# The prologue moved into the attention's block, with the first batch's projections in a row and its first head group prepared by halves

### What is the reference?

```python
mod = (silu(c) @ wmod).reshape(4, 6, 1, 256)            # sa, ca, ga, sb, cb, gb for each batch
ga = sign(ga) * maximum(abs(ga), 0.25)                  # the same for gb
h = layernorm(x) * (1 + ca) + sa                        # x: 4 batches x 1024 tokens x 256
q, k, v = top4_of_16(h @ wq.T), top4_of_16(h @ wk.T), top4_of_16(h @ wv.T)   # by magnitude, 16 heads of 16
s = q @ k.T / 4, causal; only the 64 largest scores of a row stay
x = x + ga * (softmax(s) @ v) @ wo.T
h = layernorm(x) * (1 + cb) + sb
x = x + gb * moe(h)                                     # 8 experts, each takes its 512 best tokens
```

### Which lines change?

The separate first block is gone. Its loads, constants and modulation run inside the attention's block, on tiles that alias `p_buf` and `o_t`, which are not yet in use. x of batch 0 is loaded straight into `xr`, in two halves, the first right behind c. Only the modulation columns that the first norm needs (`first_mod`, 4 of 12 column blocks) come ahead of the first projection; the others (`other_mod`) come after the projections, and the rows (`mod_as_rows`, `finish_mod`) inside group 0. ScalarE instead of VectorE copies the turned weights. Both halves of batch 0 have their own modulated tile, odd tiles have a second set of `y_` buffers, and keys and queries of group 0 are prepared for tokens 0 to 511 and 512 to 1023 apart. What is left out of `finish_mod`'s neighbours (`silu`, `take_c`, `take_first_mod`) and of the query halves is the arithmetic of before on a part of its tile.

```diff
-        pro = ExitStack()
...
-        with nc.Block() as blk:
-            @blk.sync
-            def _(sp):
...
-        pro.close()
+        s_const, s_cload, s_mload, s_wload = sem("s_const"), sem("s_cload"), sem("s_mload"), [sem(f"s_wload{i}") for i in range(3)]
+        s_ld, s_tab, s_mload2 = sem("s_ld"), sem("s_tab"), sem("s_mload2")
...
+        wmod_sb = flat_p[:, 4096:4096 + KD * 6 * D].rearrange("p (k m) -> p k m", k=KD)
+        w_nat = flat_p[:, 0:3 * KD * D].rearrange("p (w k c) -> p w k c", w=3, k=KD)
+        y_abs2 = flat_p[:, 1536:2304].rearrange("p (j d) -> p j d", d=HD)
+        h_t2 = flat_p[:, 3072:3072 + KD * 512].rearrange("p (k t) -> p k t", k=KD)
+        y_val2 = flat_p[:, 2304:3072].rearrange("p (j d) -> p j d", d=HD)
+        c_sb, c_sig, g_row, g_row2 = (o_t[0:B, 0, i * D:(i + 1) * D] for i in range(4))
...
+        def y_of(b, t):
+            if b == 0 and t % 2:
+                return y_abs2, y_val2, y_one2[:, :, :]
+            return y_abs1[:, :, :], y_val1[:, :, :], y_one1[:, :, :]
+        def h_of(b, half):
+            return h_t2 if b == 0 and half else h_t[:, :, :]
+        def y_turn(b, t):
+            i = NT * b + t
+            return i if b else i - 1
+        def staged(kind, n):
+            if n == 0:
+                return 1 + (kind[0] == "Q") + 2 * int(kind[1])
+            return 2 * n + 3 + (kind[0] == "Q")
...
+                def mod_cols(o, lo, hi):
+                    for m6 in range(lo * KD, hi * KD):
+                        for k in range(KD):
+                            m = pe.matmul(o[:, (m6 - lo * KD) * B:(m6 - lo * KD + 1) * B], wmod_sb[:, k, m6 * P:(m6 + 1) * P],
+                                          c_t[:, k, :], start=k == 0, stop=k == KD - 1)
+                    return m
+                def first_mod():
+                    m_begin(("M01",))
+                    pe.wait_ge(s_mload, 16)
+                    pe.wait_ge(f_ct, 1)
+                    mod_cols(ps[:, 7, :], 0, 2).then_inc(f_mfull, 1)
+                def other_mod():
+                    u = ("MT",)
+                    begin(u)
+                    pe.wait_ge(s_mload2, 16)
+                    mod_cols(buf(u)[:, 0, :], 2, 6).then_inc(full_of(u)[0], 1)
+                def mod_as_rows():
+                    u = ("MR",)
+                    begin(u)
+                    for bank, lo, n in ((0, 3 * D, 2 * D), (1, 5 * D, D)):
+                        for k in range(KD):
+                            m = pe.matmul(buf(u)[0:B, bank, 0:n], c_t[:, k, :], wmod_sb[:, k, lo:lo + n],
+                                          start=k == 0, stop=k == KD - 1)
+                    m.then_inc(full_of(u)[0], 1)
+                def turn_w(i):
+                    u = ("WT", i)
+                    begin(u)
+                    for w in ((0, 1), (2,))[i]:
+                        pe.wait_ge(s_wload[w], 16)
+                        for k in range(KD):
+                            for h in range(KD):
+                                m = pe.transpose(buf(u)[:, w % 2, k * D + h * P:k * D + (h + 1) * P],
+                                                 w_nat[:, w, h, k * P:(k + 1) * P], ident[:, :])
+                    m.then_inc(full_of(u)[0], 1)
...
+                        mod_as_rows()
+                        pe.wait_ge(f_kp, 2)
+                        pe.wait_ge(f_uq, 2)
...
+                turn_c()
+                first_mod()
                 turn_x(0, 0)
-                for t in range(4):
+                turn_w(0)
+                turn_w(1)
+                project(0, 0)
+                turn_x(0, 1)
+                for t in range(1, NT):
                     project(0, t)
-                turn_x(0, 1)
-                for t in range(4, NT):
-                    project(0, t)
-                for kind in ("K0", "K1", "Q0", "Q1"):
-                    rows(kind, 0)
+                rows("K0", 0)
+                rows("Q0", 0)
+                other_mod()
+                pe.wait_ge(f_ones, 1)
                 zero_rank(0)
                 own_key(0)
+                rows("K1", 0)
+                rows("Q1", 0)
                 lost(0)
                 for gi in range(GA):
...
+                sp.dma_start(c_sb, c).then_inc(s_cload, 16)
+                sp.dma_start(xr[:, 0:4, 0:D], x_v[0, :, 0:4]).then_inc(f_x0[0], 16)
+                wm = wmod.rearrange("(k p) m -> p k m", p=P)
+                sp.dma_start(wmod_sb[:, :, 0:2 * D], wm[:, :, 0:2 * D]).then_inc(s_mload, 16)
+                for i, w in enumerate((wq, wk, wv)):
+                    sp.dma_start(w_nat[:, i, :, :], w.rearrange("(k p) c -> p k c", p=P)).then_inc(s_wload[i], 16)
+                sp.dma_start(xr[:, 4:8, 0:D], x_v[0, :, 4:8]).then_inc(f_x0[1], 16)
+                sp.dma_start(wmod_sb[:, :, 2 * D:6 * D], wm[:, :, 2 * D:6 * D]).then_inc(s_mload2, 16)
+                sp.dma_start(wo_nat[:, :, :], wo.rearrange("(k p) c -> p k c", p=P)).then_inc(s_ld, 16)
+                sp.dma_start(rw_sb[:, :, :], router_w.rearrange("(k p) e -> p k e", p=P)).then_inc(s_ld, 16)
+                sp.dma_start(rb_sb[:, :], router_b.rearrange("(o e) -> o e", o=1)).then_inc(s_ld, 16)
                 load_x(1, 0)
+                sp.wait_ge(f_mod, 1)
+                sp.dma_start(gb_table, mod_rows[:, 2 * D:3 * D]).then_inc(s_tab, 16)
...
+                def take_w(i):
+                    act.wait_ge(*full_of(("WT", i)))
+                    for w in ((0, 1), (2,))[i]:
+                        act.activation(w_t[:, :, w * D:(w + 1) * D],
+                                       buf(("WT", i))[:, w % 2, :].rearrange("p (k d) -> p k d", k=KD), ACT.Copy).then_inc(f_wt, 1)
+                    act.drain().then_inc(free_of(("WT", i))[0], 1)
+                def take_mod_cols():
+                    act.wait_ge(*full_of(("MT",)))
+                    act.activation(mod_t[:, 2:6, :, :], buf(("MT",))[:, 0, 0:4 * KD * B].rearrange(
+                        "p (j k b) -> p j k b", j=4, k=KD), ACT.Copy).then_inc(free_of(("MT",))[0], 1)
...
+                def stage_half(half):
+                    act.wait_ge(f_keep, 4 * half + 4)
+                    ts = slice(4 * half, 4 * half + 4)
+                    for dst, lo in ((k_st, NH), (q_st, 0)):
+                        for s in range(2):
+                            m = act.activation(dst[:, 0, ts, :, s, :], qk[:, ts, lo:lo + HG, :], ACT.Copy)
+                        m.then_inc(f_stage, 1)
...
+                    if y_turn(b, t) > 0:
+                        act.wait_ge(f_one, y_turn(b, t))
+                        act.wait_ge(f_keep, y_turn(b, t))
+                    act.activation(y_abs.rearrange("p h d -> p (h d)"), y, ACT.Abs).then_inc(f_yev, 1)
+                    act.activation(y_val.rearrange("p h d -> p (h d)"), y, ACT.Copy).then_inc(free_of(u)[0], 1)
...
+                act.wait_ge(s_cload, 16)
+                act.activation(c_sig, c_sb, ACT.Exp, scale=-1.0)
+                act.drain().then_inc(f_cexp, 1)
+                take_w(0)
+                take_w(1)
+                evict_y(0, 0)
+                for t in range(1, 7):
                     evict_y(0, t)
-                    count_kept(0, t)
-                stage(0)
-                for kind in ("K0", "K1", "Q0", "Q1"):
-                    rows(kind, 0)
-                stage(1)
+                    count_kept(0, t - 1)
+                stage_half(0)
+                evict_y(0, 7)
+                act.wait_ge(f_ones, 1)
+                rows("K0", 0)
+                rows("Q0", 0)
+                count_kept(0, 6)
+                count_kept(0, 7)
+                take_mod_cols()
+                stage_half(1)
+                rows("K1", 0)
+                rows("Q1", 0)
...
+                    if gi == 0:
+                        stage(1)
+                    if g in (0, 1) and gi:
                         stage(gi + 2)
                     if g == 3 and more:
                         stage(gi + 1)
                     exps(gi, 1)
+                    if gi == 0:
+                        take_mod_rows()
+                        stage(2)
...
+                def finish_mod():
+                    dve.wait_ge(f_mraw, 1)
+                    for g, out_g, tmp in ((mod_t[:, 2, :, :].rearrange("p k b -> p (k b)"), None, g_abs[:, 0:KD * B]),
+                                          (g_row, mod_rows[:, 2 * D:3 * D], g_row2)):
+                        s = g_abs[:, KD * B:2 * KD * B] if out_g is None else c_sig
+                        dve.scalar_tensor_tensor(tmp, g, -1.0, g, ALU.mult, ALU.max)
+                        dve.tensor_scalar(s, g, 0.0, 2.0, ALU.is_ge, ALU.mult)
+                        dve.drain()
+                        dve.tensor_scalar(tmp, tmp, 0.25, None, ALU.max)
+                        dve.drain()
+                        dve.scalar_tensor_tensor(g if out_g is None else out_g, s, -1.0, tmp, ALU.add, ALU.mult)
+                    v = mod_t[:, 4, :, :].rearrange("p k b -> p (k b)")
```

(198 more changed lines are left out.)

120 lines of the change are left out of this document (66 added, 54 removed).

### Where does the old version spend its time?

The page is one execution under the profiler, slowest core; times in us unless marked ns, Lnnn a source line. Parts: engine busy times, 40 slices in busy tenths (PEclk is TensorE's granted clock), DMA queues, the critical chain, the costliest instruction groups (busy, mean ns, idle before and its releaser), DMA issues. The chain is left out here.

```text
span 1166.5 us, 19195 instructions
## 1 busy us (share of the span) xinstructions
PE 978.1 (84%) x7592; PEld 545.0 (47%) x7592; DVE 652.7 (56%) x1378; ACT 506.7 (43%) x680; POOL 186.3 (16%) x280
## 2 busy tenths in 40 slices
PE   6453899999999999899998999998501799999996
PEld 4222344444444445454445453446401476666664
DVE  2445657756657764759666556643367555554441
ACT  0043666777466774556675646660000111111120
POOL 1231003200012200013110000000000434334322
PEclk9675999999899998999999899997555799999998
DMA  2200000000010001010000210002271244342211
GB/s 91 73 18 1 1 19 20 1 2 1 1 55 19 1 1 41 34 55 2 1 2 1 74 37 1 2 1 75 72 278 68 57 105 109 106 109 40 24 15 22
DMA packets 35456, 47.75 MB, mean 41 GB/s; under 512 B 2010, under 2 KB 31778, under 8 KB 35234
## 3 DMA queue, kind: packets, MB, share of 16 engines
q1 hardware_dynamic: 29218, 37.93, 9.7%
q0 software_dynamic: 6144, 8.52, 4.4%
HBM read 33.73 MB, written 12.72 MB: 40 GB/s over the span
## 5 line engine op out<-in xcount | busy, mean ns | idle before, releaser
L850 ACT ACTIVATE p_buf<-ps 128x1024 f32<-128x1024 f32 x288 | 279.2, 1023 | 188.3 <-PE ps L460 124.0
L451 PE MATMUL ps<-qx,kd 32*128 32x512 f32 (+3 forms) x1280 | 146.3, 527 | 23.6 <-DVE p_buf L1068 19.8
L482 PE MATMUL ps<-p_buf,vv 128*17 128x512 f32 (+3 forms) x1664 | 157.0, 479 | 0.0
L1824 ACT ACTIVATE h_t<-ps,b_t 128x512 f32<-128x512 f32 x64 | 44.0, 687 | 244.3 <-PE ps L1764 244.3
L1068 DVE SCALAR_TENSOR_TENSOR p_buf<-ps,p_buf 128x1024 f32<-128x1024 f32 x64 | 76.1, 1221 | 81.6 <-ACT p_buf L850 75.5
L1764 PE MATMUL ps<-tok_t,w_sb 128*128 128x512 f32 x256 | 114.1, 604 | 0.0
L1774 PE MATMUL ps<-w_sb,h_t 128*128 128x256 f32 x512 | 112.5, 380 | 0.8 <-ACT h_t L1824 0.8
L1774 PEld LDWEIGHTS ps<-w_sb,h_t 128*128 128x128 f32 x512 | 96.6, 190 | 15.3 <-ACT h_t L1824 1.6
L397 PE MATMUL ps<-w_t,h_t 128*128 128x512 f32 (+1 forms) x256 | 93.7, 514 | 8.8 <-DVEq L986 8.6
L451 PEld LDWEIGHTS ps<-qx,kd 32*128 32x128 f32 x1280 | 52.5, 189 | 64.5 <-issue 47.4
L1764 PEld LDWEIGHTS ps<-tok_t,w_sb 128*128 128x128 f32 x256 | 49.2, 194 | 59.2 <-issue 58.9
(11 more groups left out here) (249 smaller groups left out, 1444.9 us busy)
## 6 DMA issues: line engine op xcount, KB each, us to landing
w_sb<-in_L_ffn_w_dram SPq DMA_DIRECT2D x16, 1024.0 KB, 8.6
h_table<-xr SPq DMA_DIRECT2D x4, 1056.0 KB, 4.6
x_in<-in_L_attn_x_dram SPq DMA_DIRECT2D x8, 512.0 KB, 3.5
xr<-in_L_attn_x_dram SPq DMA_DIRECT2D x4, 1024.0 KB, 5.5
out_dram<-xr SPq DMA_DIRECT2D x4, 1024.0 KB, 4.8
wmod_sb<-in_L_wmod_dram SPq DMA_DIRECT2D x1, 1536.0 KB
b_sb<-in_L_ffn_b_dram SPq DMA_DIRECT2D x1, 1024.0 KB, 9.5
gb_sb<-gb_table SPq DMA_DIRECT2D x1, 512.0 KB, 10.2
```

The lines of the kernel that those rows point to most:

```text
L451: pe.matmul(o, key, qx[r, par, t0:t0 + w], start=True, stop=False)
L482: m = pe.matmul(ps[32 * h:32 * h + HD + 1, 6, o:o + w], vv[:, (gi // NG) % 2, i, HG * (gi % NG) + h, :], p_of(gi, u)[:, h, lo:lo + w], sta ...
L850: act.activation(p_of(gi, u)[:, 2 * a:2 * a + 2, :], buf(w), ACT.Exp, scale=0.25).then_inc(free_of(w)[0], 1)
L1824: act.activation(h1_t[:, f, :], ps[:, L1_BANKS[f % 3], :], ACT.Relu, bias=b1_t[:, e * FO + f:e * FO + f + 1]).then_inc(s_h1, 1)
```

### How long did it take before?

| what | us |
|---|---|
| median of 3 runs | 1168.53 (1168.46 to 1172.29) |
| profiled execution, its own time | 1168.28 |
| span of its trace | 1166.5 |
| PE / VectorE (DVE) / ScalarE (ACT) / GpSimd (POOL) busy in the span | 978.1 / 652.7 / 506.7 / 186.3 |
| PE busy from 0 to 33 us | 17.85 |
| PE busy from 46.3 to 92 us, granted clock 0.76 | 26.62 |
| PE busy from 92 to 107 us, granted clock 0.50 | 4.97 |
| PE busy from 107 to 175 us, granted clock 0.89 | 58.49 |

### What was predicted before the run?

Before the first scores no engine is full: one chain through all bounds the time. First scores 49 us earlier, less 5 us given back in the first group, net 44 us, giving 1124.5 us, range 1115 to 1136 us.

### Faster or slower?

Run time went down by 3.6%.

The kernel takes 1128.68 us (median of 4 runs, 1124.21 to 1128.87) against 1168.49 us before (median of 4 runs as well): 39.8 us less, ratio 0.9643 with a 95% interval of 0.9612 to 0.9674. The profiled execution took 1128.57 us, its span is 1126.9 us. On another chip, with other runs of both kernels, it was 1126.42 against 1170.86 us, ratio 0.961 (0.9581 to 0.9638).

The account below looks back on a forecast made before the run.

Parts of the forecast that it names:

- First projection near 18 us: Before the first scores: x behind c and a third of the column matmuls ahead start it 28 us earlier.
- A tile about every 3 us, and 25 us from first projection to staging: Projection tiles: two buffer sets cut the 4.93 us period to 3 us, and projection to staging from 48 to 25 us.
- The forecast's reason for the rest: First projection to staging: staging starts after half of the tiles instead of all, part of the 25 instead of 48 us.
- 23 us from staging to scores: Staging to first scores: about 23 us, half scans shorter, but tile 7 on VectorE and the second half's transposes added.
- 5 us given back in group 0: First group: deferred modulation and second-half work return an estimated 5 us of the 49 us won before it.
- four items: First group: modulation rows (TensorE), their finishing (VectorE), second half's keys and queries, one more staging (ScalarE); 5 us in all.
- The later groups and the experts only move forward: After the first group: later groups and experts only shift earlier, leaving the net gain of 44 us.

### Why the prediction held in time, and which step of it failed

The time, 1128.68 us, lies in the range of 1115 to 1136 us and 4.2 us above the forecast of 1124.5. The main cause is the one forecast: ahead of the first scores the kernel was a single chain through all engines, and the change cut this chain from 114.90 us to 64.25 us; 44.94 us of the 50.65 were left at the end of group 0, the first of the 16 head groups.

- **First projection near 18 us: 16.89 us, from 46.31.** With all modulation put ahead of it again, and nothing else altered, it started at 30.24 us, so deferring two thirds of the columns and all rows gave 13.35 of the 29.42 us. With x loaded behind the weights it started at 22.95 us; the early request is worth 6.06 us there (6.87 us against a second profile of the changed kernel). This agrees with the Trainium skill, "DMA: Bandwidth & Descriptors", section "Rules for kernel authors": issue a transfer early and wait on it late. Dropping the boundary between the blocks was not tried alone; it and all else have the 10 us or so that remain.
- **A tile about every 3 us, and 25 us from first projection to staging: 25.29 us, from 48.0.** Evictions lay 2.50 us apart instead of 4.93, with one hole of 5.98 us. With one set of buffers the spacing was 4.92 us again, staging started 11.9 us and group 0 ended 10.3 us later, and the kernel took 1138.62 us. The forecast's reason for the rest, that staging starts after half of the tiles, is not what ran: the last of the four tiles that staging needs was written at 36.59 us, but in ScalarE's program staging stands behind seven of the eight evictions, and it began at 42.18 us. Its 25 us fit since seven tiles at about 3 us were in front. With keys and queries of group 0 prepared in one piece staging started 5.3 us later; what is left of the 22.7 us was not tried alone.
- **23 us from staging to scores: 22.07 us, from 20.59.** Preparing group 0 by halves of the tokens shortens nothing there; the first half starts earlier. In one piece the first scores came 3.9 us and the end of group 0 2.7 us later. The 6.83 us of the remaining modulation columns, which TensorE ran in this stretch, cost nothing there: with them moved ahead of the first projection it took 22.06 us (56.75 to 78.81 us).
- **5 us given back in group 0: 5.71 us (50.65 - 44.94).** The forecast listed four items without weighing them. It was the deferred modulation alone: with all of it put ahead of the first projection, the stretch from the first scores to the end of group 0 took 44.52 us, though the second half's keys and queries and the extra staging were left in it; it took 44.44 before the change and 50.15 after it. At the third scores it is the modulation rows' matmuls, 4.75 us in front of them: with these moved out, the third scores followed the first by 9.8 us instead of 15.16. But that kernel got only 3.0 us by the end of group 0: TensorE then waited 1.97 us for VectorE, with the finishing of the modulation among the work in front, and ran the next 3.4 us at half clock.
- **"The later groups and the experts only move forward": this step failed.** The lead fell from 44.94 us at the end of group 0 to 39.99 us at the end of the last group, under unchanged instructions. TensorE ran 47.5 us of that stretch at half of its clock instead of 37.5 us, and (47.5 - 37.5) / 2 = 5.0 us are the loss of 4.95. Over eight profiles of seven kernels the length of this stretch less half of its time at half clock is 619.4 to 620.2 us. So the loss belongs to where such stretches fell in the execution, not to the operations: in the profile with group 0 in one piece they were 34.1 us long, and the loss was a gain of 1.2 us. That profile is the fastest execution of its kernel, 1125.76 us at a mean granted clock of 0.919; the other three, at 0.911 to 0.913, took 1130.21 to 1133.19 us.

Had that step been right the kernel would have taken 1168.49 - 44.94 = 1123.6 us, within 1 us of the forecast.

### What carries over to other kernels?

A prologue in which no engine is full is a chain: read from the timeline where the first dependent operation starts, and ask of each thing ahead of it whether that operation needs it. Work that is deferred out of such a chain is paid for where it lands: here 4.75 us of TensorE in a full stretch, when it had a wait of 3.91 us shortly before, and behind it the deferred work of VectorE. When two kernels share a long tail, take the lag between them at several places of the tail; if it drifts, compare the granted clock there before looking for a cause in the change.

### What did the runs show of the hardware?

After the same wait of TensorE the granted clock fell in one kernel and not in another. The changed kernel at 665.14 us, with the matmuls behind its wait for VectorE:

```profile
665.14 1.39 PE L401 MATMUL ps<-qx,kd 32*128 32x512 f32 x8 [0.99 <-DVE p_buf L1204]
...
667.93 2.15 PE L432 MATMUL ps<-p_buf,vv 128*17 128x512 f32 x16
```

The same place in the kernel with group 0 in one piece:

```profile
664.76 1.14 PE L397 MATMUL ps<-qx,kd 32*128 32x512 f32 x8 [0.98 <-DVE p_buf L1193]
...
666.63 1.49 PE L428 MATMUL ps<-p_buf,vv 128*17 128x512 f32 x16
```

The wait is 0.99 and 0.98 us, the 16 matmuls behind it take 2.15 and 1.49 us. The two levels agree with the Trainium skill, "TensorE: Matmul & The Clock Gate", section "What's actually happening", which has 1.2 and 2.4 GHz and nothing between: the modulation rows took 4.75 us from 74.73 us on, most of which was granted half speed, and 2.74 us where the clock was full. A wait doesn't have to come first either: in the changed kernel the clock also fell at 594.22 us, for 10.24 us, after 8.00 us at full clock in which TensorE was busy 7.76 us. What decides stays open. The two profiles of the changed kernel agreed in it (47.5 and 47.6 us at half clock from the second to the last copy), but its executions did not: of the eight, four took 1128.30 to 1128.87 us at a mean granted clock of 0.910 or 0.911, and four 1123.06 to 1126.82 us at 0.915 to 0.918.

From 42.20 to 64.25 us the changed kernel was granted 0.50 throughout, although TensorE was busy 14.43 of these 22.05 us, 6.83 of them without a break in the remaining modulation columns. So about a third of the chain that is left ahead of the first scores runs on a slow TensorE; what a full clock would give there no run shows.
